# Even token blocks transposed by DMA at both layer boundaries, and group 2 of the weights dequantized amid the load of x

**Profiler page.** How to read it: one execution, slowest core, us unless ns; L and a number is a source line. 1 busy time by engine, 2 the same in 40 slices (tenths; PEclk the granted TensorE clock), 3 DMA queues, 4 the chain that set the end, 5 groups by cost and what they waited for, 6 DMA issues and landing times.

```text
span 1447.7 us, 20112 instructions; the slowest of 8 cores (1441.4 to 1447.7 us)
## 1 busy us (share of the span) xinstructions
PE 1374.7 (95%) x6650; PEld 643.8 (44%) x6784; DVE 930.4 (64%) x1341; ACT 194.8 (13%) x296; POOL 151.8 (10%) x139
## 2 busy tenths in 40 slices
PE   1789999999999979999999999998999999999999
PEld 0444444444444444444444444445444444444444
DVE  6977887787788753645645546466866566475571
ACT  2521001001001051110110100107011011011010
POOL 2770000000000062000000000007300000000000
PEclk9999999999999989999999999999999999999999
DMA  9915464453443444646546446454344344234241
GB/s 260 304 37 135 125 177 123 137 163 98 140 141 103 137 97 149 170 115 188 145 130 187 140 136 179 110 182 88 110 126 147 99 130 150 86 133 149 81 146 58
DMA packets 120245, 199.55 MB, mean 138 GB/s; under 512 B 28496, under 2 KB 33616, under 8 KB 118608
## 3 DMA queue, kind: packets, MB, share of 16 engines
q1 hardware_dynamic: 105168, 176.23, 41.3%
q10 hardware_dynamic: 9216, 16.78, 3.1%
q0 software_dynamic: 5760, 5.25, 3.0%
HBM read 182.48 MB, written 16.78 MB: 138 GB/s over the span
## 4 chain that ended last, share of the span: by engine, by line
PE 91%; DVE 3%; issue 3%; ACT 1%; DMA 1%; SPq 0%; DVEq 0%; ACTq 0%
PE ps L801 89%; PE ps L777 2%; DMA ring<-qd 1%; ACT xnT L415 1%; DVE stats L562 1%; DVE ring L540 1%; DVE ring L522 0%; DVE ring L530 0%; DVE xnT L592 0%; ACT xnT L408 0%; DVE mv L568 0%; SPq L355 0%; ACT nmi L400 0%; SPq L311 0%; DVE mv L572 0%
## 5 line engine op out<-in xcount | busy, mean ns | idle before, releaser
L801 PE MATMUL ps<-ring,xnT 128*128 128x512 bf16 x6010 | 1340.7, 381 | 46.8 <-ACT xnT L415 28.7
L801 PEld LDWEIGHTS ps<-ring,xnT 128*128 128x128 bf16 x6144 | 599.1, 98 | 754.5 <-issue 52.8
L522 DVE TENSOR_TENSOR ring<-ring,S 128x1024 bf16<-128x1024 int16 x256 | 317.0, 1245 | 160.4 <-DMA ring<-qd 160.1
L422 ACT ACTIVATE ps<-bias_sb 128x512 f32<-128x512 bf16 x168 | 100.8, 602 | 1024.6 <-DVE R L552 682.2
L540 DVE TENSOR_TENSOR ring<-wst,bm 128x512 bf16<-128x512 f32 x234 | 151.7, 682 | 94.9 <-PE ps L801 70.0
L530 DVE TENSOR_TENSOR ring<-ring,Z 128x1024 bf16<-128x1024 bf16 x256 | 175.6, 700 | 0.0
L552 DVE SCALAR_TENSOR_TENSOR R<-ps,R 128x512 f32<-128x512 f32 x128 | 84.5, 682 | 95.7 <-PE ps L801 95.7
L562 DVE BATCH_NORM_STATS2 stats<-R 128x6 f32<-128x512 f32 x192 | 126.5, 683 | 10.4 <-DMA R<-x_in 10.0
L485 POOL TENSOR_SCALAR xnT<-R,istd,nmi 128x1024 bf16<-128x1024 f32 x69 | 92.1, 1347 | 143.8 <-ACT nmi L400 130.5
L550 DVE TENSOR_TENSOR R<-ps,R 128x512 f32<-128x512 f32 x64 | 44.2, 690 | 94.8 <-PE ps L801 94.8
L777 PE MATMUL ps<-idn_sb,xnT 128*128 128x128 bf16 x640 | 54.5, 236 | 23.0 <-ACT xnT L408 19.6
(11 more groups left out here) (12 smaller groups left out, 32.6 us busy)
## 6 DMA issues: line engine op xcount, KB each, us to landing
ring<-qd SPq DMA_DIRECT2D x256, 256.0 KB, 4.3
wst<-wd SPq DMA_DIRECT2D x234, 256.0 KB, 3.8
mk<-md SPq DMA_DIRECT2D x64, 256.0 KB, 6.5
y<-R ACTq DMA_DIRECT2D x64, 256.0 KB, 2.5
R<-x_in SPq DMA_DIRECT2D x12, 1024.0 KB, 24.0
xnT<-wd SPq DMA_DIRECT2D x22, 256.0 KB, 6.1
R<-x_in SPq DMA_DIRECT2D x8, 512.0 KB, 19.7
S<-sd SPq DMA_DIRECT2D x16, 256.0 KB, 4.4
```

The source lines that it names most:

```text
L422: sc.activation(ps[t][:], bias_sb[:], AF.Identity).then_inc(a_pf, 1)
L522: v.tensor_tensor(w.rearrange("p (a b) -> p a b", a=2), w.bitcast(I16).rearrange("p (a b) -> p a b", a=2), bass.AP(S4, 0, [[512, 128], [0, ...
L801: ins = te.matmul(ps[t][:], xnT[:, t * D + 128 * k:t * D + 128 * (k + 1)], ring[ring_slot(G)][:, 512 * kk:512 * (kk + 1)], start=(k == 0 a ...
```

**Timings so far.**

| quantity | value |
|---|---|
| time, median of three runs | 1451.46 us |
| profiled execution: its own time, and span of the slowest core | 1449.22 us, 1447.7 us |
| TensorE busy in the span | 1374.7 us (95%) |
| chain that ended last, TensorE's share | 91% |
| matmuls of the products (L801) | 6,010 recorded, 1340.7 us, idle before them 46.8 us |
| transposes on TensorE (L777) | 640 matmuls, 54.5 us, idle before them 23.0 us |
| VectorE: scale of 128x1024 (L522); zero of 128x1024 (L530) | 1245 ns; 700 ns each |
| VectorE: statistics of 128x512 (L562) | 683 ns each |
| GpSimd: normalizing a piece (L485); ScalarE: the same (L408) | 1347 ns; 1235 ns each |
| ScalarE: copying a transposed piece (L415); VectorE: the same (L592) | 1018 ns; 686 ns each |

**Computes.**

```python
def ffn(x, qweight, scales, scaled_zeros, bias):          # layers 0 and 2
    w = qweight.astype(jnp.float32) * scales + scaled_zeros
    return jnp.einsum('bsi,oi->bso', x, w.reshape(O, I)) + bias

def attn(data, mask, weight, bias):                        # layer 1
    bm = mask.reshape(Nb, BH, Kb, BW).sum(axis=(1, 3)) > 0
    wb = weight.reshape(Nb, BH, Kb, BW) * bm[:, None, :, None]
    return jnp.einsum('bsk,nk->bsn', data, wb.reshape(N, K)) + bias

x = x + 0.5 * ffn(_layernorm(x), ...)
x = x + attn(_layernorm(x), ...)
x = x + 0.5 * ffn(_layernorm(x), ...)
```

**Change tried.** At both layer boundaries the DMA transposes blocks 0, 2, 4 and 6, and TensorE blocks 1, 3, 5 and 7, one each in the last block of a layer and in three blocks of the next one's first two groups. The order of rows becomes 0, 2, 1, 4, 3, 6, 5, 7. Weight tiles 8 to 15 of layer 1 get other places, and the rows of block 6 wait for 11 masked tiles and not 16. In layer 0 group 2's integers are loaded after x's block 3, dequantized after the statistics of blocks 3 and 4, and its products of blocks 0 to 2 come ahead of `block(0, 7)`; ScalarE copies block 0's transposed pieces without waiting for block 1, and runs one square root at the start.

```diff
 def w_slot(i):
-    if 10 <= i < 16:
-        return (12, 14, 15, 13, 16, 17)[i - 10]
+    if 8 <= i < 16:
+        return (13, 16, 17, 1, 0, 12, 14, 15)[i - 8]
 def by_act(l, t, k):
     if l:
-        return k < (2 if t > 3 else 1)
+        return k < 2
 def by_dma(l, t):
-    return l > 0 and t in (4, 6)
+    return l > 0 and t % 2 == 0
 def copied_by_act(l, t, k):
-    return by_pe(l, t, k) and (k >= 2 if l else t < 7)
+    return by_pe(l, t, k) and (t in (1, 7) and k >= 2 if l else t < 7)
 def rows_order(l):
-    return (0, 1, 2, 3, 4, 6, 5, 7) if l else tuple(range(8))
+    return (0, 2, 1, 4, 3, 6, 5, 7) if l else tuple(range(8))
 def tr_bank(l, t, k):
-    return k if t < 2 else 4 + k
+    return {1: k + 1, 3: (5, 6, 7, 4)[k], 5: k + 4, 7: 5 + k % 3}[t]
 # rows_free(eng, l, t, k)
             if l == 1 and t == 6:
-                eng.wait_ge(v_wm, 16)
+                eng.wait_ge(v_wm, 11)
 # sync_program
-                if 10 <= i < 16:
-                    sy.wait_ge(p_free, 4 * 31)
+                if 8 <= i < 16 and w_slot(i) >= 6:
+                    sy.wait_ge(p_free, 4 * (29 + (0 if w_slot(i) < 14 else 1 + w_slot(i) % 2)))
         for t in range(2, NB):
             load_x(t)
-        load_q(2, 0, 4)
+            if t == 3:
+                load_q(2, 0, 4)
             if G == 34:
-                transpose_pieces(1, 4)
-                transpose_pieces(1, 6)
+                for t in range(0, NB, 2):
+                    transpose_pieces(1, t)
...
             if G == 65:
-                transpose_pieces(2, 4)
-                transpose_pieces(2, 6)
+                for t in range(0, NB, 2):
+                    transpose_pieces(2, t)
 # scalar_program
+        sc.wait_ge(g_one, 1)
+        sc.activation(istd[:, 7:8], nmi[:, 7:8], AF.Sqrt)
...
+                copy_transposed(0, 0)
                 for t in range(1, NB):
-                    copy_transposed(0, t - 1, (0, 1))
                     scale_of(0, t)
-                    copy_transposed(0, t - 1, (2, 3))
+                    if t > 1:
+                        copy_transposed(0, t - 1, (3,))
                     normalize(0, t)
+                    copy_transposed(0, t, (0, 1, 2))
...
+                scale_of(l, 1)
+                scale_of(l, 2)
+                normalize(l, 2)
+                normalize(l, 1)
+                scale_of(l, 3)
+                scale_of(l, 4)
+                normalize(l, 4)
+                copy_transposed(l, 1)
+                normalize(l, 3)
...
 # vector_program, boundary(l)
             for t in range(2, NB):
+                if t == 7:
+                    copy_transposed(l + 1, 1)
                 accumulate(l, 7, t)
...
-                if t == 5:
-                    copy_transposed(l + 1, 0)
+                if l == 0 and t == 3:
+                    mask_tile(10)
+                if l == 1 and t == 3:
+                    times_scale(65, 0)
+                if l == 1 and t == 4:
+                    plus_zero(65, 0)
...
-            copy_transposed(l + 1, 1)
 # vector_program, layer 0
+            elif t in (3, 4):
+                times_scale(2, 2 * t - 6)
+                times_scale(2, 2 * t - 5)
+                plus_zero(2, 2 * t - 6)
+                plus_zero(2, 2 * t - 5)
...
-        for k in range(4):
-            times_scale(2, k)
-            copy_transposed(0, 7, (k,))
-            plus_zero(2, k)
+        copy_transposed(0, 7)
 # tensor_program
-        for t in range(2, 7):
-            block(0, t, (0, t + 1), {3: 0, 7: 1})
-            block(1, t, (0, t + 1), {3: 2, 7: 3})
+        for t in range(2, 6):
+            block(0, t, (0, t + 1))
+            block(1, t)
+        block(2, 0)
+        block(2, 1)
+        block(0, 6, (0, 7), {1: 0, 5: 1})
+        block(1, 6, (0, 7), {1: 2, 5: 3})
+        block(2, 2)
         block(0, 7)
         block(1, 7)
+        for t in range(3, NB):
+            block(2, t)
         for l in range(3):
             G = 32 * l
             if l:
                 for t in range(4):
-                    block(G, t, (l, t + 2) if t < 2 else None)
+                    block(G, t, (l, 3) if t == 2 else None)
                 for t in range(4):
-                    block(G + 1, t, (l, 5 + 2 * t // 3) if t in (0, 3) else None)
+                    block(G + 1, t, (l, 5) if t == 0 else None)
+                for t in range(4, NB):
+                    block(G, t, (l, 7) if t == 4 else None)
+                for t in range(4, NB):
+                    block(G + 1, t)
...
-                    tr = {5: 0, 7: 1}.get(t) if G % 32 == 31 and l < 2 else None
+                    block(G, t, (l + 1, 1) if G % 32 == 31 and l < 2 and t == 7 else None)
```

More of the change, by code:

```diff
@@ L216, in build_nc @@
     s_wt = [sem(f"wt_in{i}") for i in range(18)]
-    s_xt = [[sem(f"piece_transposed{t}_{k}") for k in range(4)] for t in (4, 6)]
+    s_xt = [[sem(f"piece_transposed{t}_{k}") for k in range(4)] for t in (0, 2, 4, 6)]
     s_y = sem("y_out")
@@ L243, in build_nc @@
     g_xn = sem("g_piece")
+    g_one = sem("g_one")
     g_half = sem("g_bias_halved")
@@ L280, in copied @@
         if by_dma(l, t):
-            eng.wait_ge(s_xt[t // 2 - 2][k], 16 * l)
+            eng.wait_ge(s_xt[t // 2][k], 16 * l)
         elif copied_by_act(l, t, k):
@@ L298, in rows_free @@
             if l == 1 and t == 6:
-                eng.wait_ge(v_wm, 16)
+                eng.wait_ge(v_wm, 11)
         elif t and by_dma(l, t - 1):
-            eng.wait_ge(s_xt[(t - 1) // 2 - 2][k], 16 * l)
+            eng.wait_ge(s_xt[t // 2][k], 16 * l)
     def sync_program(sy):
@@ L349, in transpose_pieces @@
                 dst = bass.AP(xnT, t * D + 1024 * k, [[NB * D, 128], [128, 8], [1, 128]])
-                sy.dma_start(out=dst, in_=rows_place(l, t, k), transpose=True).then_inc(s_xt[t // 2 - 2][k], 16)
+                sy.dma_start(out=dst, in_=rows_place(l, t, k), transpose=True).then_inc(s_xt[t // 2][k], 16)
         def load_x(t):
@@ L359, in sync_program @@
         load_scales(0, 0)
+        load_q(0, 0, 1)
         sy.dma_start(out=idn_sb[:], in_=idn).then_inc(s_id, 16)
-        load_q(0, 0, 4)
+        load_q(0, 1, 4)
         load_x(1)
@@ L427, in store @@
                          in_=Rap(t, 512 * s, 512)).then_inc(s_y, 16)
+        sc.wait_ge(g_one, 1)
+        sc.activation(istd[:, 7:8], nmi[:, 7:8], AF.Sqrt)
         for l in range(3):
+            scale_of(l, 0)
+            normalize(l, 0)
             if l == 0:
-                scale_of(0, 0)
-                normalize(0, 0)
+                copy_transposed(0, 0)
                 for t in range(1, NB):
-                    copy_transposed(0, t - 1, (0, 1))
                     scale_of(0, t)
-                    copy_transposed(0, t - 1, (2, 3))
+                    if t > 1:
+                        copy_transposed(0, t - 1, (3,))
                     normalize(0, t)
+                    copy_transposed(0, t, (0, 1, 2))
             else:
[L439 to L443, removed]
+                scale_of(l, 1)
[7 more added lines that the diff above has]
+                normalize(l, 3)
                 scale_of(l, 5)
@@ L446, in scalar_program @@
                 normalize(l, 6)
-                copy_transposed(l, 3)
                 normalize(l, 5)
                 scale_of(l, 7)
-                copy_transposed(l, 5)
                 normalize(l, 7)
@@ L497, in add_bias @@
                 g.tensor_tensor(Rap(t, 0, 512), bias_sb[:], Rap(t, 0, 512), ALU.add).then_inc(g_b, 1)
+        g.memset(nmi[:, 7:8], 1.0).then_inc(g_one, 1)
+        g.wait_ge(s_x[0][1], 16)
         load_zeros(0, 0)
@@ L503, in gpsimd_program @@
             if l == 0:
+                g.wait_ge(p_free, 4 * 2)
                 load_bias(0, 0)
@@ L640, in last_of_slab_masked @@
                 accumulate(l, s, t)
-                mask_tile(8 * (G - 32) + t)
+                if t < 4:
+                    mask_tile(8 * (G - 32) + 2 * t)
+                    mask_tile(8 * (G - 32) + 2 * t + 1)
         def boundary(l):
@@ L713, in vector_program @@
             slab_stats(1, 6, t)
-        for i in range(8):
+        for i in range(10):
             mask_tile(i)
         boundary(0)
[L717 to L722, removed]
+        for n in range(8):
+            copy_transposed(1, 3 + n // 4 * 2, (n % 4,))
+            if n < 5:
+                mask_tile(11 + n)
         copy_transposed(1, 7)
@@ L742, in vector_program @@
         boundary(1)
+        times_scale(65, 1)
         for n in range(4):
[L744 to L748, removed]
+            copy_transposed(2, 3, (n,))
+            if n < 2:
+                times_scale(65, n + 2)
+            if n < 3:
+                plus_zero(65, n + 1)
         copy_transposed(2, 5)
@@ L816, in tensor_program @@
             transpose_piece(0, 1, k)
-        block(0, 1, (0, 2), {3: 0, 7: 1})
-        block(1, 0, (0, 2), {3: 2, 7: 3})
+        block(0, 1)
+        block(1, 0, (0, 2))
         block(1, 1)
-        for t in range(2, 7):
```

(15 more changed lines are left out.)

**Forecast.** TensorE, busy for 95% of the span, was taken to bound the kernel. Gains of 4 us (load of x), 8 us (first boundary) and 3 us (second) sum to 15 us, 13 counted: 1438 us, between 1428 and 1449.

**Outcome.** Slower: a run takes 0.73% more time than it did.

The changed kernel takes 1461.78 us (median of four runs, 1459.22 to 1463.39) against 1451.57 us before: a ratio of 1.0073, 95% interval 1.0058 to 1.0089. It is slower, by some 10 us. Some executions fall into a slower state, in which cores of one die show a lower granted clock: the medians count them (here one of the four before, at 1573.75 us), while the ratios and intervals leave them out. The profiled execution took 1459.22 us, with a span of 1457.6 us on its slowest core.

The account below looks back on a forecast made before the run.

Parts of the forecast that it names:

- Only three places: Load of x and both layer boundaries: with TensorE busy 95% of the span, only its waits, low clock and transposes there count.
- Load of x: Layer 0's start: copy waits of 1.37 us a block hidden, early group 2 products, VectorE's work against; net 4 us gained.
- 5.2 us of group 2's products: Load of x: three products of group 2 ahead of block 7 fill 5.2 us before TensorE's long run.
- VectorE's 7.8 us of early scale and zero work: Load of x: group 2's four scales and zeros, 7.8 us, precede the last statistics, so block 7 comes later.
- First boundary: Layer 0 to 1: shorter copy wait, less low clock, 3.6 us fewer transposes, some 3 us new waits; net 8 us gained.
- The transposes: Each boundary: two blocks fewer on TensorE save 8 pieces x 0.45 us = 3.6 us.
- The low clock: First boundary: some 3 us of low clock behind the wait for ScalarE's copies should shrink.
- The wait of 5.2 us for ScalarE's copies: First boundary: copies stood behind block 6's normalizing, which waited for 16 masked tiles; this 5.2 us wait should shrink.
- the new waits: First boundary: new TensorE waits for the DMA's rows take back some 3 us.
- Second boundary: Layer 1 to 2: 3.6 us fewer transposes and part of the low clock's cost, less 1.9 us on VectorE; net 3 us gained.
- The rival: Boundaries: sixteen transposes in one queue, not overlapping, bring block 6 after 53 us; end near 1465 us; chance of slower 0.08.

**Why the prediction was wrong.**

The main cause is one line that the prediction did not price: GpSimd was made to wait for the end of group 1 before it loads layer 0's first bias. With that wait taken out of the changed kernel, the time fell from 1461.78 to 1447.59 us, from 1.0073 to 0.9970 of the kernel before, and the stretch to the end of slab 1 from 194.1 to 182.6 us (181.0 before).

GpSimd works its program off in order, and the load of slab 1's zeros stands in it behind the bias load, the halving, eight additions and the next bias load. The Trainium skill's page "Perfetto Trace Analysis", in the section "Tensor Engine Instruction (MATMUL, LD_WEIGHTS)", says that ScalarE, VectorE and GpSimd execute strictly first in, first out; the trace agrees, with the zeros issued at 126.16 us, 3.9 us behind the bias load of 122.27. They came in 6.8 us later, and VectorE, which adds them to group 4's weights, had waited 8.6 us for them. The change also put three products of group 2 ahead of group 1's last block, and the bias load began at 105.40 us in place of 84.38. Each alone cost little at group 4. With the wait added to the kernel before, TensorE lost 0.6 us there and the time was 0.9985 of before; with the advance and no wait, TensorE lost 1.2 us. Together they cost 9.4 us of idle TensorE on the slowest core and the lower clock behind it.

The line is not the whole of it: with it taken out, 1447.59 us is still some 10 us above the 1438 us forecast, because the gains that were added up came out smaller. Point by point, as the prediction put it:

- *Only three places can move the time, and TensorE's waits, clock and transposes there carry the sum.* This is the step that failed. It looked at TensorE, VectorE and ScalarE, and took GpSimd's transfers as given. The loss arose at a fourth place, the start of slab 1 at 127 us, where in the kernel before TensorE did not wait at all: the stretch to the end of slab 1 took 13.1 us longer than before (medians of the cores), and with the line taken out 1.6 us longer.
- *Load of x, 4 us gained: 5.2 us of group 2's products fill a wait, and VectorE's 7.8 us of early scale and zero work take some back.* TensorE's waits for ScalarE's copies did shrink, from 22.0 us in the first 130 us to 5.8, but waits for the rows that GpSimd normalizes rose from 0.8 to 13.4 us, and the net was zero or worse. The term that was set too small is VectorE's: the last of x's statistics began at 75.2 us in the kernel before and at 82.0 us in a run without this wait and without a second new one, ahead of GpSimd's first load of zeros, so most of the 7.8 us came back. TensorE's last unbroken run began at 92.58 us with ten blocks to go to group 3, and in the changed kernel at 98.94 us with eight and a quarter. Without the two waits it began at 95.42 us on the slowest core; two matmuls and one block of 1.73 us later, near 97.6 us, came block 7, 5.0 us later than before, which uses up the 5.2 us of early products. TensorE then still waited 2.5 us for group 4, the first of slab 1, whose integers came late: group 3's were issued at 98.27 us in place of 93.69, since their place is free only when block 7 is through group 0, and group 4's, behind slab 1's scales, at 111.05 in place of 108.19. All this is read from traces. The kernels with old and new load of x, both with the new boundaries and neither with the waits, took 1448.23 and 1446.01 us with overlapping intervals.
- *First boundary, 8 us gained.* The direction held, the size did not: with layer 1's first slab that stretch gained 3.3 us. The transposes were priced well: over the whole run TensorE was busy with them for 46.1 us in place of 54.5, 8.4 us less, where 7.2 were forecast for the two boundaries. The low clock, of which 3 us were to go, stayed: the granted clock was 0.90 from 500 to 570 us in both kernels. The wait of 5.2 us for ScalarE's copies went, but the new waits, forecast at some 3 us, came to more than all of the old ones. TensorE's waits from 480 to 570 us in the changed kernel (L799 transposes, L823 multiplies; L411 normalizes, L418 and L606 copy transposed pieces):

```profile
PE ps L799 <- ACT xnT L411: 5.3, 1, 5.3
PE ps L823 <- DVE xnT L606: 3.6, 1, 3.6
PE ps L823 <- ACT xnT L418: 1.3, 1, 1.3
```

  Their sum is 10.2 us; before it was 9.1 us. The longest is for block 1's rows, which ScalarE normalizes behind block 2's.
- *Second boundary, 3 us gained.* It was 0.6 us slower. The waits from 950 to 1040 us (L564 accumulates):

```profile
PE ps L823 <- DVE xnT L606: 5.9, 1, 5.9
PE ps L799 <- DVE R L564: 2.0, 1, 2.0
PE ps L823 <- ACT xnT L418: 1.3, 1, 1.3
```

  9.2 us, where the kernel before had 5.3: the 3.9 us more take back the 3.6 us of fewer transposes. The clock did not gain either: 0.93 from 970 to 1040 us, where it was 0.95. VectorE's timeline shows the 5.9 us arise, with scales and zeros of group 65 between the copies of block 3:

```profile
1002.40 0.69 DVE L606 COPY xnT<-ps 128x1024 bf16<-128x1024 bf16 x1 [0.64 <-PE ps L799]
1003.01 2.10 DVE L536 TENSOR_TENSOR ring<-ring,S 128x1024 bf16<-128x1024 int16 x1
1005.04 0.68 DVE L544 TENSOR_TENSOR ring<-ring,Z 128x1024 bf16<-128x1024 bf16 x1
...
1009.82 0.68 DVE L606 COPY xnT<-ps 128x1024 bf16<-128x1024 bf16 x1
```

  TensorE went on at 1010.85 us, after the last copy. This, and the cause of the first boundary's waits, are read from traces; no run changed them.
- *The rival, sixteen transposes that do not overlap, with the end near 1465 us.* Its time came close to the measured one by accident. At the second boundary the sixteen were issued within 24.0 us, each landing 3.3 us after its issue (median), not one behind the other in 53 us; and with only the boundaries and layer 1's masking changed the kernel took 0.9969 of before.
- *Not seen at all:* layer 1 gained 2.5 us away from the boundaries. There the change masks two weight tiles behind each of a slab's first four accumulations, where it was one behind each of eight, and the waits of some 0.25 us at each slab, 1.8 us in seven, are gone from the trace. No run tried that alone.

**What to carry to other kernels.**

List every wait that a change adds, on every engine, the ones that look idle too; then follow what stands behind it in that engine's program to the first transfer that another engine needs, and put its new time beside the time of need. Two edits can each be nearly harmless and cost 10 us together, when one makes an engine wait for an event and the other makes that event later. And work moved into a gap is worth only what it does not push: here the last block came later by as much as the early group had filled.

**What the runs showed of the hardware.**

VectorE's work with the weights and GpSimd's bias additions slow each other where they run at the same time. In the kernel before, with the additions running from 91 to 103 us, a scale of 128x1024 took 2.1 us, and alone 1.2:

```profile
96.63 4.23 DVE L522 TENSOR_TENSOR ring<-ring,S 128x1024 bf16<-128x1024 int16 x2 [3.33 <-DMA ring<-qd]
...
105.06 1.21 DVE L522 TENSOR_TENSOR ring<-ring,S 128x1024 bf16<-128x1024 int16 x1
```

GpSimd's eight additions took 12.44 us there and 9.83 us in the changed kernel, where the wait keeps most of them away from the scales. The Trainium skill's page "SBUF — State Buffer", in the section "SBUF: two separate sides", describes a pair of ports that the two engines hold in turn for a whole instruction when VectorE has two inputs in SBUF and GpSimd reads it; the rows fit it, since the 0.9 us added to a scale is less than one addition's 1.15 us (the median), but no run here tells such turns from another cause.
